# A decoder layer on eight cores: routing weights and selector over 128 rows, and linear-attention features by one min/max operation on centred weights

### What does this kernel compute?

```python
def linear_attention(x):                   # 8 heads of 16, 128 features each, blocks of 32 tokens
    q, k, v = jnp.split(x @ w_qkv.T, 3, axis=-1)
    qp = elu(einsum('bhcsd,hdf->bhcsf', q, proj)) + 1.0
    kp = elu(einsum('bhcsd,hdf->bhcsf', k, proj)) + 1.0
    kv = einsum('bhcsf,bhcsd->bhcfd', kp, v)
    num = einsum('bhcsf,bhcfd->bhcsd', qp, kv)
    z = 1.0 / (einsum('bhcsf,bhcf->bhcs', qp, kp.sum(axis=3)) + 1e-08)
    return merge_heads(num * z[..., None]) @ w_out.T + b_out

def ffn(x):                                # 32 experts, 8 chosen; one shared expert
    aff = sigmoid(x @ Wr + br)
    top_v, top_i = top_k(aff, 8)
    w_full = scatter(top_i, top_v / (top_v.sum(-1) + 1e-9))       # tokens x 32, zero elsewhere
    gate = silu(einsum('th,ehi->eti', x, Wg) + bg[:, None, :])    # inner width 64
    up = einsum('th,ehi->eti', x, Wu) + bu[:, None, :]
    down = einsum('eti,eih->eth', gate * up, Wd) + bd[:, None, :]
    return shared_expert(x) + einsum('te,eth->th', w_full, down)

x = x + linear_attention(layernorm(x))
x = x + cross_attention(layernorm(x), ctx)
x = x + ffn(layernorm(x))
```

### Which lines change?

The routing weights of a token, high parts and low parts, are laid out twice, over 128 rows instead of 64 (`WS`, `WT`). The selector has 128 rows with ones for the high and the low part of one copy, so that its product runs over 128 rows. The down bias is laid out over the same 128 rows as high, high, low, low parts, and one product replaces two.

The attention weights of query, key and value are centred over the input features on VectorE, so that a constant added to the normalised input drops out of them. The normalised input is scaled by e and gets e added; with 1/D added to the folded weights the feature product holds e(x+1). The exponential with scale 1/e then gives exp(x+1) = e exp(x), and elu(x)+1, times e, is max(min(e exp(x), e), e(x+1)): one VectorE operation for each head instead of two. The value weights, centred too, are turned by a transpose on TensorE instead of being loaded turned. The denominator of the attention takes the factors of e out again.

```diff
@@ -33,6 +33,7 @@
 DEN_EPS = 1e-8
+GAIN = float(np.float32(np.e))
@@ -49,8 +50,8 @@
-FOLD = {"wqk": (0, 2 * D), "proj": (2 * D, 4 * NF)}
-ATT = {"wv": (0, D), "wo": (D, D), "bout": (2 * D, D)}
+FOLD = {"wqkv": (0, 3 * D), "proj": (3 * D, 4 * NF)}
+ATT = {"wo": (0, D), "bout": (D, D)}
 XAT = {"wq": (0, STACK), "wk": (STACK, STACK), "wv": (2 * STACK, D), "wo": (2 * STACK + D, D),
@@ -174,9 +177,9 @@
         UP = [sb(f"UP{i}", [P, NU, P], F32R) for i in range(2)]
-        SEL = KB[0][:, :, :, :].rearrange("p b j k -> p (b j) k")[0:2 * E, :, :]
+        SEL = KB[0][:, :, :, :].rearrange("p b j k -> p (b j) k")
         WR = [sb(f"WR{i}", [P, E], F32R) for i in range(2)]
-        BD = [sb(f"BD{i}", [2 * E, D], F32R) for i in range(2)]
+        BD = sb("BD", [P, D], F32R)
         lg = lanes("lg", [P, NB, E])
@@ -184,8 +187,8 @@
         wsum = lanes("wsum", [P, NB])
-        WS = lanes("WS", [P, NB, 2 * E], F32R)
-        WT = lanes("WT", [2 * E, LW], F32R)
+        WS = lanes("WS", [P, NB, P], F32R)
+        WT = lanes("WT", [P, LW], F32R)
@@ -340,7 +345,11 @@
             def norm_scale(l, k):
                 pool.wait_ge(ln_mv[l], NB * (k + 1))
-                pool.tensor_scalar(veps[l][:, :], mv[l][:, :, 1], EPS, None, ALU.add).then_inc(ln_eps[l], 1)
+                if k == 0:
+                    pool.tensor_scalar(veps[l][:, :], mv[l][:, :, 1], EPS, GAIN ** -2, ALU.add,
+                                       ALU.mult).then_inc(ln_eps[l], 1)
+                else:
+                    pool.tensor_scalar(veps[l][:, :], mv[l][:, :, 1], EPS, None, ALU.add).then_inc(ln_eps[l], 1)
                 pool.wait_ge(ln_eps[l], k + 1)
@@ -439,18 +448,18 @@
                 act.activation(CH[:, h0:h0 + 4, :], fold_bank[i][:, :].rearrange("p (h f) -> p h f", f=NF),
-                               ACT.Copy).then_inc(c_hi, 1)
+                               ACT.Copy, bias=1.0 / D).then_inc(c_hi, 1)
             def norm_hi(l, k):
                 act.wait_ge(xt_full[l], k + 1)
-                act.activation(XTH[l][:, :], lane_t[l], ACT.Copy).then_inc(xt_hi[l], 1)
+                act.activation(XTH[l][:, :], lane_t[l], ACT.Copy, bias=GAIN if k == 0 else 0.0).then_inc(xt_hi[l], 1)
             def features(n):
...
                     act.wait_ge(a_phi, n - 2)
-                act.activation(expf[n % 3], feat_bank[n % 3][:, :], ACT.Exp).then_inc(a_exp, 1)
+                act.activation(expf[n % 3], feat_bank[n % 3][:, :], ACT.Exp, scale=1.0 / GAIN).then_inc(a_exp, 1)
@@ -523,7 +532,7 @@
             def weights_out(l):
                 act.wait_ge(r_wp[l], 1)
-                act.activation(WT[l][:, :], lane_t[l][0:2 * E, :], ACT.Copy).then_inc(r_wt[l], 1)
+                act.activation(WT[l][:, :], lane_t[l], ACT.Copy).then_inc(r_wt[l], 1)
@@ -549,12 +558,12 @@
                 act.activation(SEL[:, half * n:(half + 1) * n, :].rearrange("p u (e c) -> p (u e) c", e=2),
-                               consts[0:2 * E, P + half * 2 * n:P + (half + 1) * 2 * n].unsqueeze(2)
-                               .to_broadcast([2 * E, 2 * n, FI]), ACT.Copy).then_inc(sel_ok, 1)
+                               consts[:, P + half * 2 * n:P + (half + 1) * 2 * n].unsqueeze(2)
+                               .to_broadcast([P, 2 * n, FI]), ACT.Copy).then_inc(sel_ok, 1)
             def value_weights_hi():
-                act.wait_ge(ld_att, 16)
-                act.activation(WVH[:, :], of(att, ATT, "wv"), ACT.Copy).then_inc(wv_hi, 1)
+                act.wait_ge(wv_t, 1)
+                act.activation(WVH[:, :], proj_bank[:, 0:D], ACT.Copy).then_inc(wv_hi, 1)
@@ -566,14 +575,14 @@
+            fold_hi(0, 1, 0)
+            norm_hi(0, 0)
+            fold_hi(1, 0, 0)
+            fold_hi(2, 1, 1)
+            norm_hi(1, 0)
             value_weights_hi()
-            fold_hi(0, 1, 0)
-            fold_hi(1, 0, 0)
-            norm_hi(0, 0)
-            fold_hi(2, 1, 1)
+            features(0)
             cross_weights_hi()
-            features(0)
-            norm_hi(1, 0)
             features(1)
@@ -702,32 +711,44 @@
             def norm_lo(l, k):
                 dve.wait_ge(xt_hi[l], k + 1)
-                dve.tensor_tensor(XTL[l][:, :], lane_t[l], XTH[l][:, :].bitcast(F32), ALU.subtract).then_inc(xt_lo[l], 1)
+                if k == 0:
+                    dve.scalar_tensor_tensor(out=XTL[l][:, :], in0=lane_t[l], scalar=GAIN, in1=XTH[l][:, :].bitcast(F32),
+                                             op0=ALU.add, op1=ALU.subtract).then_inc(xt_lo[l], 1)
+                else:
+                    dve.tensor_tensor(XTL[l][:, :], lane_t[l], XTH[l][:, :].bitcast(F32),
+                                      ALU.subtract).then_inc(xt_lo[l], 1)
+
+            def weights_centred():
+
+                for half in range(2):
+                    dve.wait_ge(ld_fold[half], 16)
+                w = of(fold, FOLD, "wqkv").rearrange("p (m d) -> p m d", m=3)
+                dve.tensor_reduce(wsums[:, :], w, AX.X, ALU.add).then_inc(w_sum, 1)
+                dve.wait_ge(w_sum, 1)
+                dve.scalar_tensor_tensor(out=wc[:, :, :], in0=wsums[:, :].unsqueeze(2).to_broadcast([P, 3, D]),
+                                         scalar=-1.0 / D, in1=w, op0=ALU.mult, op1=ALU.add).then_inc(w_cent, 1)
             def fold_lo(i, qk, half):
                 h0 = qk * AH + 4 * half
-                dve.tensor_tensor(CL[:, h0:h0 + 4, :], fold_bank[i][:, :].rearrange("p (h f) -> p h f", f=NF),
-                                  CH[:, h0:h0 + 4, :].bitcast(F32), ALU.subtract).then_inc(c_lo, 1)
-
-            def features_cap(n):
+                dve.scalar_tensor_tensor(out=CL[:, h0:h0 + 4, :].rearrange("p h f -> p (h f)"), in0=fold_bank[i][:, :],
+                                         scalar=1.0 / D, in1=CH[:, h0:h0 + 4, :].bitcast(F32).rearrange("p h f -> p (h f)"),
+                                         op0=ALU.add, op1=ALU.subtract).then_inc(c_lo, 1)
+
+            def features(n):
                 dve.wait_ge(a_exp, n + 1)
-                dve.tensor_scalar(expf[n % 3], expf[n % 3], 1.0, None, ALU.min).then_inc(a_cap, 1)
-
-            def features(n):
-
-                dve.wait_ge(a_cap, n + 1)
                 if n >= 3:
                     dve.wait_ge(a_score, n - 2)
-                dve.scalar_tensor_tensor(out=phi[n % 3], in0=feat_bank[n % 3][:, :], scalar=0.0,
-                                         in1=expf[n % 3], op0=ALU.max, op1=ALU.add).then_inc(a_phi, 1)
+                dve.scalar_tensor_tensor(out=phi[n % 3], in0=expf[n % 3], scalar=GAIN, in1=feat_bank[n % 3][:, :],
+                                         op0=ALU.min, op1=ALU.max).then_inc(a_phi, 1)
             def normalise(l):
...
                 dve.wait_ge(o_full[l], 2)
-                dve.tensor_scalar(den[l][:, :, :], o[:, :, :, AHD], DEN_EPS, None, ALU.add).then_inc(o_den[l], 1)
+                dve.tensor_scalar(den[l][:, :, :], o[:, :, :, AHD], DEN_EPS * GAIN ** 2, GAIN, ALU.add,
+                                  ALU.mult).then_inc(o_den[l], 1)
                 dve.wait_ge(o_den[l], 1)
@@ -821,9 +842,11 @@
                                        wsum[l][:, :].unsqueeze(2).to_broadcast([P, NB, E]), ALU.mult))
-                done(dve.tensor_copy(WS[l][:, :, 0:E], wfull[l][:, :, :]))
-                dve.tensor_tensor(WS[l][:, :, E:2 * E], wfull[l][:, :, :], WS[l][:, :, 0:E].bitcast(F32),
-                                  ALU.subtract).then_inc(r_w[l], 1)
+                parts = WS[l][:, :, :].rearrange("p b (r c e) -> p b r c e", r=2, c=2)
+                hi, lo = parts[:, :, :, 0, :], parts[:, :, :, 1, :]
+                twice = wfull[l][:, :, :].unsqueeze(2).to_broadcast([P, NB, 2, E])
+                done(dve.tensor_copy(hi, twice))
+                dve.tensor_tensor(lo, twice, hi.bitcast(F32), ALU.subtract).then_inc(r_w[l], 1)
@@ -854,7 +877,7 @@
             def value_weights_lo():
                 dve.wait_ge(wv_hi, 1)
-                dve.tensor_tensor(WVL[:, :], of(att, ATT, "wv"), WVH[:, :].bitcast(F32),
+                dve.tensor_tensor(WVL[:, :], proj_bank[:, 0:D], WVH[:, :].bitcast(F32),
                                   ALU.subtract).then_inc(wv_lo, 1)
@@ -870,11 +893,12 @@
             def routing_weights():
                 dve.tensor_copy(WR[0][:, :], of(rt, RT, "wr")).then_inc(rt_hi, 1)
-                dve.tensor_copy(BD[0][:, :], of(rt, RT, "bd")[0:2 * E, :]).then_inc(rt_hi, 1)
+                dve.tensor_copy(BD[:, :], of(rt, RT, "bd")).then_inc(rt_hi, 1)
                 dve.wait_ge(rt_hi, 2)
                                   ALU.subtract).then_inc(rt_lo, 1)
-                dve.tensor_tensor(BD[1][:, :], of(rt, RT, "bd")[0:2 * E, :], BD[0][:, :].bitcast(F32),
+                low = slice(2 * E, 4 * E)
+                dve.tensor_tensor(BD[low, :], of(rt, RT, "bd")[low, :], BD[low, :].bitcast(F32),
                                   ALU.subtract).then_inc(rt_lo, 1)
@@ -883,59 +907,44 @@
 
 
             moments(0, 0)
```

(59 more changed lines are left out.)

### What did one profiled run look like?

The page is one execution under the profiler, slowest core; times in us unless marked ns, Lnnn a source line. Parts: engine busy times, 40 slices in busy tenths (PEclk is TensorE's granted clock), DMA queues, the critical chain, the costliest instruction groups (busy, mean ns, idle before and its releaser), DMA issues.

```text
span 146.3 us, 3284 instructions; the slowest of 8 cores (141.4 to 146.3 us)
## 1 busy us (share of the span) xinstructions
PE 131.2 (90%) x1277; PEld 102.2 (70%) x1277; DVE 98.2 (67%) x257; ACT 72.8 (50%) x141; POOL 30.1 (21%) x50
## 2 busy tenths in 40 slices
PE   7699985799867986999998899999999999999991
PEld 2234984588746975887877777878867787888770
DVE  1165498995799569778797964766985454455531
ACT  3044498755993852566685842234932341322221
POOL 7255429970077012100020000200000000000000
PEclk9955599857996599599999999999999999999999
DMA  4799800000000016000000000000000001000001
GB/s 65 203 268 323 305 26 0 0 4 2 7 0 4 0 31 278 0 4 0 0 4 2 0 0 4 0 0 0 0 0 4 0 2 36 0 0 4 2 0 36
DMA packets 2415, 5.92 MB, mean 40 GB/s; under 512 B 224, under 2 KB 1632, under 8 KB 2016
## 3 DMA queue, kind: packets, MB, share of 16 engines
q1 hardware_dynamic: 2400, 5.71, 13.0%
HBM read 5.45 MB, written 0.26 MB: 39 GB/s over the span
## 4 chain that ended last, share of the span: by engine, by line
PE 66%; DVE 20%; issue 5%; ACT 4%; DMA 4%; SPq 0%; DVEq 0%; ACTq 0%
PE bank L1268 13%; PE bank L1014 9%; PE bank L1015 8%; PE bank L1016 8%; PE bank L1251 6%; PE bank L1034 4%; PE bank L1020 4%; PE bank L1186 4%; DMA fold<-fold_in 4%; DVE negm L770 3%; PE bank L1166 2%; DVE expf L716 2%; PE bank L1079 1%; PE bank L1204 1%; DVE os_flat L716 1%
## 5 line engine op out<-in xcount | busy, mean ns | idle before, releaser
L532 ACT ACTIVATE phi<-bank,rt 128x256 f32<-128x256 f32 x34 | 16.0, 475 | 33.5 <-PE bank L1016 33.5
L1268 PE MATMUL bank<-expf,raw_gate 128*128 128x256 f32 x68 | 23.0, 426 | 0.0
L836 DVE SCALAR_TENSOR_TENSOR upm<-bank,rt,phi 128x256 f32<-128x256 f32 x22 | 10.7, 484 | 13.5 <-ACT phi L532 13.4
L1014 PE MATMUL bank<-XTH,CH 128*128 128x256 f32 x32 | 12.1, 377 | 3.9 <-DVE os_flat L723 1.8
L1014 PE MATMUL bank<-XTH,GATE 128*128 128x256 f32 x34 | 14.9, 437 | 0.1
L1268 PEld LDWEIGHTS bank<-expf,raw_gate 128*128 128x128 f32 x68 | 10.3, 188 | 4.3 <-DVE expf L836 0.3
L1251 PE MATMUL bank<-WT,KB 64*128 64x256 f32 x32 | 12.2, 383 | 0.0
L1014 PEld LDWEIGHTS bank<-XTH,CH 128*128 128x128 f32 x32 | 7.9, 248 | 5.4 <-DVE phi L723 1.8
L488 ACT ACTIVATE KB<-KS,xat 128x512 fp32r<-128x512 f32 x16 | 10.7, 714 | 1.3 <-DVE KS L756 1.3
L770 DVE TENSOR_REDUCE negm<-bank 128x4 f32<-128x512 f32 x16 | 10.3, 684 | 1.5 <-PE bank L1166 1.4
L1015 PE MATMUL bank<-XTL,CH 128*128 128x256 f32 x32 | 10.9, 341 | 0.0
(11 more groups left out here) (153 smaller groups left out, 314.0 us busy)
## 6 DMA issues: line engine op xcount, KB each, us to landing
raw_gate<-gate_in SPq DMA_DIRECT2D x1, 1088.0 KB, 11.8
raw_up<-up_in SPq DMA_DIRECT2D x1, 1088.0 KB, 14.1
raw_gate<-down_in SPq DMA_DIRECT2D x1, 1088.0 KB, 4.9
xat<-xat_in SPq DMA_DIRECT2D x1, 775.5 KB, 7.5
fold<-fold_in SPq DMA_DIRECT2D x2, 192.0 KB, 5.1
X<-x_in SPq DMA_DIRECT2D x2, 128.0 KB, 3.6
ctxT<-ctx_in SPq DMA_DIRECT2D x1, 256.0 KB, 8.3
out<-XB SPq DMA_DIRECT2D x2, 128.0 KB, 1.9
```

Source lines behind the costliest of these rows:

```text
L532: act.activation(silu[n % 3], gu_bank[n % 2][:, 0:LW], ACT.Silu, bias=of(rt, RT, "gate_b")[:, u:u + 1]).then_inc(f_s, 1)
L836: dve.scalar_tensor_tensor(out=dst, in0=gu_bank[n % 2][:, LW:2 * LW], scalar=of(rt, RT, "up_b")[:, u:u + 1], in1=silu[n % 3], op0=ALU.add, ...
L1014: pe.matmul(dst, wh, mh, start=start, stop=False)
L1268: pe.matmul(dst, raw_down[:, u, :], hid[n % 4], start=first, stop=last).then_inc(f_d, 1)
```

### How fast was the old version?

| | before |
|---|---|
| median of 3 runs | 146.76 us (146.64 to 147.67) |
| span of the profiled execution, slowest core (core 7) | 146.3 us |
| the other cores | 141.4 to 145.0 us |
| TensorE busy | 131.2 us (90%) |
| VectorE busy | 98.2 us (67%) |
| ScalarE busy | 72.8 us (50%) |
| GpSimd busy | 30.1 us (21%) |
| chain that ended last: TensorE, VectorE, ScalarE | 66%, 20%, 4% |
| granted clock of TensorE, 6.4 to 14.5 us | 0.56 |
| granted clock of TensorE, 26 to 32 us | 0.66 |
| granted clock of TensorE, 44 to 52 us | 0.57 |
| granted clock of TensorE, 80 us to the end | 1.00 |

### Faster or slower?

Change in run time: -7.5%.

The kernel after takes 137.72 us (median of 4 runs, 135.46 to 140.5), the kernel before beside it 147.21 us (4 runs, 146.64 to 148.31). The ratio is 0.9246, with a 95% interval of 0.9173 to 0.9318; it leaves out the runs in which part of the cores had a disturbed clock, and 147.21 us times 0.9246 is 136.1 us.

What follows compares the result with a forecast made beforehand. The prediction took TensorE to bound the expert stage. Gains of 8.5 us (expert gaps), 0.6 us (down bias) and 1.5 us (attention) sum to 10.6 us, 146.8 to about 136.2 us, range 132.3 to 140.5.

Steps and rivals of the forecast that it cites:

- the change of rows: Expert stage: 64 against 128 rows causes the gaps around the selector product; all close, 0.28 us a step.
- The size of the step: Expert stage: 0.33 us gained a step, 10.5 us over 32 selector steps.
- The loss to VectorE in the first steps: Expert steps 0 to 13: VectorE's routing and normalisation of lane 1 hold TensorE, losing 2 us, leaving 8.5 us.
- The single down-bias product: Expert stage: one down-bias product instead of two for each lane gains 0.6 us.
- the step that failed: Attention stage: fewer caps against a later start, net gain 1.5 us.
- the gain from the dropped caps: Attention stage: 16 caps, 10.4 us of VectorE, removed; about 4 us on the last-ending chain, perhaps 3.5 us back.
- the delay of the start: Attention stage: row sum and centring before the first fold product, needing both load halves, delay the start about 2 us.
- The forecast's rival: Expert gaps belong to the selector's operands and stay, with a delayed start: 149 us; slower by over 1%, chance 0.03.
- Its other half: Attention stage: centring delays the start 2 to 3 us at low clock; TensorE, not VectorE, holds the features.

Runs made afterwards that it cites:

- the kernel with the old attention stage: Kernel before with only the weights, selector and down bias over 128 rows, attention stage unchanged; 136.45 us, ratio 0.923.
- the attention part alone: Kernel before with only the centred attention weights and the one min/max operation for each head; 151.68 us, ratio 1.0218.
- the routing part alone: Kernel before with only the routing weights, selector and down bias over 128 rows; 136.45 us, ratio 0.923.

### Why was the prediction right in its main cause and wrong in two terms?

The forecast was 136.2 us, 10.6 us less than before; measured were 137.72 us beside 147.21 us, with a ratio of 0.9246. **The main cause of the outcome is the selector product of the expert stage.** Before, it ran over 64 rows between products over 128 rows; now it runs over 128 rows as they do. That alone took the expert step from 1.66 to 1.26 us. With this one product put back to 64 rows and all else as after, the step was 1.66 us again, the expert stage 64.6 instead of 53.6 us, and the kernel took 151.26 us beside 149.04 us for the kernel before on that chip; the attention part's loss, told below, is still in the 151.26 us.

**The gaps come from the change of rows, as forecast.** The forecast blamed the change from 128 to 64 rows and back for the gaps around the selector product. It argued from one place in the trace of before: where no selector product stood between, the down product followed an up product after 0.11 us, although the type changes there too (from fp32r, a rounded float32, to float32). It held. Issued twice in a row over 64 rows, the selector product cost 0.11 us more a step, and the second one had no gap of its own. So TensorE pays about 0.09 us on the way from 128 to 64 rows and 0.2 us on the way back, once each. The Trainium skill, "TensorEngine Tiling (Array Packing)", section "Tiling Modes", says "Mode switching requires drain", and it counts 64-row tiles as a mode of their own. By that rule a lone product over 64 rows has a gap on both sides and a second one has none; the traces agree.

**The size of the step was set too low.** The forecast took 0.33 us a step: 0.28 us for the two gaps and half of a possible 0.1 us for a weight load that is hidden again. Measured were 0.40 us: 0.09 us before the selector product, 0.20 us after it, and 0.11 us between the down product and the next gate product, 0.24 instead of 0.35 us. That last term came in full. In the trace after, the first weight load of the down product starts with the selector product (121.13 us), ahead of its own product at 121.24 us; before, it started only when the down product did, at 139.29 us.

**The loss to VectorE in the first steps was about right.** The forecast took off 2 us, because the normalisation and routing of lane 1 hold TensorE in steps 0 to 13. 32 steps at 0.40 us are 12.8 us, and 11.0 us came, so 1.8 us were lost. The longest wait of TensorE for this work on core 5 after lies between 93 and 101 us (us in total, times, longest):

```profile
PE bank L1234 <- DVE WS L849: 1.4, 1, 1.4
```

TensorE stands idle until VectorE has the routing weights of lane 1. Over the whole expert stage such waits are 2.2 us after and 1.0 us with the selector product back at 64 rows, so they account for 1.2 of the 1.8 us; where the rest is was not traced. The single down-bias product was forecast at 0.6 us; all of the routing part but the selector's rows was worth 0.8 us. In sum the routing part gave 11.8 us in the expert stage where 8.5 + 0.6 = 9.1 us were forecast, and by itself it had a ratio of 0.923.

**The attention part was the step that failed: 1.5 us of gain were forecast, and it costs time.** By itself it gave a ratio of 1.0218 (interval 1.0122 to 1.0315), 151.68 against 149.04 us. The forecast weighed two terms, and mis-sized both, above all the second. It put the gain from the dropped caps (the minimum that VectorE took for each head in an operation of its own) at 3.5 us. The stretch from the first feature product to the first gate product, which holds all changes of this part, became 2.9 us shorter (59.4 instead of 62.3 us, on cores at full clock from 20 us on), and on the slowest cores it became no shorter at all (66.8 us in both forms). It put the delay of the start at 2 us; it is 4.3 us on the cores at full clock (17.19 instead of 12.92 us) and 3.2 us on the slowest ones (16.26 instead of 13.09 us).

The term that failed in this is the delay: it was counted as waiting alone, with no term for the clock. TensorE's idle time between its warm-up products and the first fold product, 2.35 to 4.12 us in the kernel after, also brought its clock down to half, 1.2 of 2.4 GHz, so that the folds and the first features ran slowly too: 0.55 was granted from 12 to 20 us, where the kernel with the old attention stage had 0.79. With 27 warm-up products in place of 11, which fill the idle time but for 0.64 us at most, the clock was 1.00 there, a pair of folds took 1.98 us where the second pair took 3.78 us, and the features started at 13.31 to 14.02 us; that kernel took 135.83 us. With the folds started at 8.85 us in both kernels, the features started at 17.44 us with 11 warm-up products and at 13.35 us with 27, so the low clock alone costs 4.1 us there. With the clock kept, the features start 0.7 us later than with the old attention stage, by the means of eight cores (13.56 and 12.87 us). The Trainium skill, "TensorE: Matmul & The Clock Gate", section "What's actually happening", puts it as "the default state is throttled, and activity releases the throttle"; the run with 27 warm-up products agrees.

Of 10.4 us of VectorE work taken away at most 2.9 us shortened the attention and cross-attention stages. The likely reason is that ScalarE was next in line: in the 24 us from 20 us on it is busy 22.92 us, once VectorE has gone from 22.22 to 17.61 us, and VectorE then waits 2.7 us for the exponential instead of 0.4 us. No run takes work off ScalarE, so this is argued and not shown.

**The two errors partly cancel.** The routing part was 2.7 us better than forecast. The attention part was 2.8 us worse at full clock (1.3 us lost where 1.5 us were to be gained) and 4.7 us worse by its ratio (3.2 us lost). This is why the total came so close, and part of the closeness is luck: the ratio was 0.9246 in the first measurement and 0.942 by the medians of a second one, where the parts multiplied give 0.943. The forecast's rival, that the gaps belong to the operands and stay, was wrong. Its other half, that centring delays the start at a low clock, was right; the sum held the delay, at 2 us, but not the clock.

**What stays open.** On cores at full clock from 20 to 70 us the attention part costs 76.60 - 75.26 = 1.3 us up to the first gate product, while the ratio of the times says 3.2 us. The rest lies on the slowest core, which in the attention part alone had a granted clock of 0.50 to 0.60 from 44 to 70 us and ended 6.5 us after the fastest core. In the profiled executions of the two kernels with the old attention stage no core has more than 10.5 us at a low clock between 36 and 76 us (16 cores). With the new stage 9 of 48 cores have about 24 us of it in one piece, four of them in the kernel after, and these are the slowest cores of their executions. So the long stretches go with the new stage in these executions; what makes a stretch long on one core and short on the next was not shown. A longer warm-up does not remove them: with 27 warm-up products two cores still had a granted clock of 0.50 from 44 to 56 us. It is open, too, whether the attention part is worth having at all: with 27 warm-up products the whole change took 135.83 us, and the routing part alone with 11 took 136.45 us (135.11 to 137.74) on the same chip.

### What carries over to other kernels?

A matmul over fewer rows than its neighbours was not cheaper here: over 64 rows between products over 128 it cost 0.40 us more a step than over 128 rows. Such a product is worth padding with zero rows to the row count of its neighbours. Grouping it with others of its size may serve as well, as a second one right behind it cost only 0.11 us. A place in the trace where the suspect is absent (here one step without a selector) tells more about a gap than its duration does. A new operation ahead of the first matmuls must be priced with the clock that the idle time costs (here 4.1 us), and the warm-up products should reach up to it. The time of a kernel on eight cores is that of its slowest core, so a stage that gains 2.9 us on undisturbed cores can gain nothing on the one that counts. And two changes are better measured apart before they are kept together: one of these two was a loss.

### What did the runs show of the hardware that was not expected?

The change of rows also costs behind the next product. The down product starts 0.31 us after the selector product over 64 rows and, with its own weight load not ahead, hands on to the gate product after 0.35 us instead of 0.24 us. So 0.11 of the 0.40 us of a step stood one product away from its cause.

The kernel after had spans of 130.1 and 138.4 us on two cores of one execution, and all 8 us of that lay before the expert stage, where the clock of some cores stayed at half from about 44 to 68 us although TensorE was busy for 22.57 of these 24 us (core 4; 0.52 granted). Just before the fall it was busy for 0.89 of 2 us (42 to 44 us). Core 1 of the same execution was busy for 0.95 of 2 us there and fell too, but had its full clock back by 49 us. Between two measurements the ratio of the same two kernels moved from 0.925 to 0.942.
